# Gradient-loop products on quarters of the array, and attention by query chunk over both images

### What is the reference?

```python
# x: 16 images of 224x224; 8x8 patches -> 784 tokens of 64 features per image
h = patches(x) @ W.T + b
a = layernorm(h)
keys, queries, values = a @ Wk, a @ Wq, a @ Wv
alr = sigmoid(a @ Wlr + blr) * 0.1
def lmm(Ws, bs, x):
    for i in range(2):
        x = x + silu(x @ Ws[i] + bs[i])
    return x
# gradient over the tokens of all 16 images
loss = sum(mean((lmm(Ws, bs, keys) - values) ** 2, -1) * alr)
gWs, gbs = grad(loss, (Ws, bs))
nWs, nbs = adamw_step(Ws, gWs), adamw_step(bs, gbs)
h = h + lmm(nWs, nbs, queries)
a = layernorm(h)
# 4 query heads, 2 key heads of 16 features, rope, causal softmax within an image
a1 = a + attention(rmsnorm(a)) @ wo.T
f = rmsnorm(a1)
# 8 experts, top 2 by softmax of f @ router.T, each silu(f @ w1.T) * (f @ w3.T) @ w2.T
h = h + a1 + sum_e(weight_e * expert_e(f))
```

### What does the change do?

In the gradient loop the five products use 64x64 weights without the zero blocks. Each product becomes two matmuls on diagonally opposite quarters of the array; the weights of tokens (`w_z1`, `w_kw1`, `w_kmv`) go to the quarters off the diagonal (`other_half`, so the output halves are swapped), the others to the quarters on it (`same_half`). Products are issued in pairs, one of each kind, so that each pair covers all four quarters. A sixth product with the identity adds layer 1's silu to the error in PSUM, and VectorE's add for it goes. The order of the loop on TensorE and ScalarE is shifted to bring the pairs together.

In the attention the two images' work becomes one sequence. The pieces are ordered by image, then by query chunk (448 and 336 queries), then by key block; the maxima row of a chunk is made as soon as that chunk's maxima are known (16 fills for the first chunk), two heads by ScalarE and two by VectorE. The first 16 fills go round four PSUM banks and the remaining 64 round two.

```diff
-        fw = first("fw", [128, 7, 128])
-        w_tok, w_z1, w_kmv, w_turn, w_kw1, w_w1, w_w1t = [fw[:, k, :] for k in range(7)]
+        fw = first("fw", [128, 2, 128])
+        w_z1, w_kw1, w_kmv, w_w1t = [first(n, [128, D]) for n in ("w_z1", "w_kw1", "w_kmv", "w_w1t")]
+        w_tok, w_turn = [fw[:, k, :] for k in range(2)]
+        w_w1 = fraw[:, F_W1:F_W1 + D]
+        halves = [slice(a, a + D) for a in (0, D)]
...
-            in_turn(MEMORY_TURN, o=recall(), m=memory(0), n=memory(1), p=prepare(0), q=prepare(1), x=maxima(0))
-            in_turn(SCORE_TURN, u=shift(0), s=scores(0), x=maxima(1), t=shift(1))
-            in_turn(SCORE_TURN2, s=scores(1), a=after(0), r=route(0), w=spread(0))
-            in_turn(EXPERT_TURN, e=experts(0), a=after(1), r=route(1), v=spread(1))
-            in_turn(EXPERT_TURN2, e=experts(1), f=finish(0), g=finish(1))
+            in_turn(MEMORY_TURN, o=recall(), m=memory(0), n=memory(1), p=prepare(0), q=prepare(1))
+            in_turn(SECOND_TURN, x=maxima(), u=shift(), s=scores(), a=after(0), b=after(1), r=route(0), k=route(1),
+                    w=spread(0), v=spread(1), e=experts(0), g=experts(1), f=finish(0), h=finish(1))
...
-        RING = [[0, 1, 2, 3], [4, 5]]
+        WO_BANK = [7, 0]
         AFTER_BANK = [4, 0]
...
-        SHIFT_BANK = [6, 4]
+        CHUNK_BANK = [6, 7]
...
+            def same_half(bank, weights, moving, g, first, last):
+                for r in halves:
+                    ins = mm(P[r, bank, 0:GROUP_W[g]], weights(r), moving[r, :], start=first, stop=last)
+                return ins
+            def other_half(bank, weights, moving, g, first, last):
+                for k, r in enumerate(halves):
+                    ins = mm(P[halves[1 - k], bank, 0:GROUP_W[g]], weights[r, :], moving[r, :], start=first, stop=last)
+                return ins
...
-            product(B_Z1, w_z1, x1f[:, cols_of(0)], 0).then_inc(S["z1_ps"], 1)
+            other_half(B_Z1, w_z1, x1f[:, cols_of(0)], 0, True, True).then_inc(S["z1_ps"], 1)
             for g in range(GROUPS + 1):
                 if g < GROUPS:
-                    x = x1f[:, cols_of(g)]
+                    x, s1 = x1f[:, cols_of(g)], si1[g % 2][:, 0:GROUP_W[g]]
                     if g >= 1:
                         pe.wait_ge(S["t2_ready"], g)
-                    if g == 0:
+                    else:
                         pe.wait_ge(S["log_ready"], GROUPS)
-                    product(B_Z2, w_kw1, x, g, last=False)
-                    if g == 0:
-                        pe.wait_ge(S["x1f_ready"], GROUPS)
                 if g >= 1:
                     pe.wait_ge(S["dz2_ready"], g)
...
                     if g >= 2:
                         pe.wait_ge(S["dsum_ready"], g - 1)
-                    product(B_DA, w_w1t, dz2f[:, 0:GROUP_W[g - 1]], g - 1).then_inc(S["da_ps"], 1)
+                if g < GROUPS:
+                    other_half(B_Z2, w_kw1, x, g, True, False).then_inc(S["early_ps"], 1)
+                if g >= 1:
+                    same_half(B_DA, lambda r: w_w1t[r, :], dz2f[:, 0:GROUP_W[g - 1]], g - 1, True,
+                              True).then_inc(S["da_ps"], 1)
                     if g >= 2:
                         pe.wait_ge(S["dz_saved"], 2 * g - 3)
                     to_rows(dz2f, g - 1, B_DZ2, "dz_turned")
                 if g < GROUPS:
                     if g == 0:
-                        product(B_KMV, w_kmv, x, g).then_inc(S["kmv_ps"], 1)
+                        pe.wait_ge(S["x1f_ready"], GROUPS)
+                    else:
+                        pe.wait_ge(S["kmv_used"], g)
                     pe.wait_ge(S["si1_ready"], g + 1)
-                    product(B_Z2, w_w1, si1[g % 2][:, 0:GROUP_W[g]], g, first=False).then_inc(S["z2_ps"], 1)
+                    other_half(B_KMV, w_kmv, x, g, True, False).then_inc(S["early_ps"], 1)
+                    pe.wait_ge(S["early_ps"], 2 * g + 1)
+                    same_half(B_Z2, lambda r: w_w1[r, :], s1, g, False, True).then_inc(S["z2_ps"], 1)
                     if g >= 1:
-                        pe.wait_ge(S["kmv_used"], g)
-                        product(B_KMV, w_kmv, x, g).then_inc(S["kmv_ps"], 1)
+                        pe.wait_ge(S["xs_saved"], 2 * g)
+                    x1_to_rows(g)
                 if g >= 1:
...
                         pe.wait_ge(S["dz_saved"], 2 * g - 2)
                     to_rows(dz1f, g - 1, B_DZ1, "dz_turned")
-                if g < GROUPS:
-                    if g >= 1:
-                        pe.wait_ge(S["xs_saved"], 2 * g)
-                    x1_to_rows(g)
                 if g == 0:
                     pe.wait_ge(S["own_ready"], OWN)
...
                 if g + 1 < GROUPS:
                     pe.wait_ge(S["t1_ready"], g + 1)
-                    product(B_Z1, w_z1, x1f[:, cols_of(g + 1)], g + 1).then_inc(S["z1_ps"], 1)
+                    other_half(B_Z1, w_z1, x1f[:, cols_of(g + 1)], g + 1, True, True).then_inc(S["z1_ps"], 1)
+                if g < GROUPS:
+                    pe.wait_ge(S["early_ps"], 2 * g + 2)
+                    same_half(B_KMV, lambda r: ident[r, r], s1, g, False, True).then_inc(S["kmv_ps"], 1)
                 if g >= 1:
                     gradient(g - 1)
...
-            def maxima(i):
+            def maxima():
                 pe.wait_ge(S["qx_zero"], 2 * OWN)
                 pe.wait_ge(S["masks_ready"], 1)
-                pe.wait_ge(SP[i]["rows0_ready"], 3)
-                pe.wait_ge(SP[i]["rows1_ready"], 3)
-                ring, f = RING[i], 0
-                for qt in range(NT):
-                    for h in range(NH):
...
-                            if f >= len(ring):
-                                pe.wait_ge(S["smax_read"], FILLS * i + f + 1 - len(ring))
...
-            def shift(i):
-                pe.wait_ge(S["max_ready"], i + 1)
-                if not i:
-                    for c in range(2):
-                        pe.wait_ge(SP[1][f"rows{c}_ready"], 3)
-                for c, (t0, t1) in enumerate(CHUNKS):
-                    for t in range(t0, t1):
-                        last = mm(P[64:96, SHIFT_BANK[i] + c, (t - t0) * TP:(t - t0 + 1) * TP], mx[i][:, t, :],
-                                  ident[0:TP, 0:TP], start=True, stop=True)
-                    last.then_inc(S["mxt_ps"], 1)
-                yield
-            def scores(i):
-                if i:
-                    pe.wait_ge(S["exp_done"], 22)
+                f = 0
+                for i in range(OWN):
+                    pe.wait_ge(SP[i]["rows0_ready"], 3)
+                    pe.wait_ge(SP[i]["rows1_ready"], 3)
+                    for qt in range(NT):
+                        for h in range(NH):
+                            for k0, k1 in key_chunks(qt):
+                                if f == FIRST_FILLS:
+                                    pe.wait_ge(SP[1]["rows0_ready"], 3)
+                                    pe.wait_ge(SP[1]["rows1_ready"], 3)
+                                if fill_again(f):
+                                    pe.wait_ge(S["smax_read"], fill_again(f))
...
+            def shift():
+                for i in range(OWN):
+                    for c, (t0, t1) in enumerate(CHUNKS):
+                        if c == 0:
+                            pe.wait_ge(S["smax_read"], FILLS * i + FIRST_FILLS)
+                        else:
+                            pe.wait_ge(S["max_ready"], i + 1)
+                        if i == 0:
+                            pe.wait_ge(S["recall_silu2"], 2)
+                            for k in range(2):
+                                pe.wait_ge(SP[1][f"rows{k}_ready"], 3)
+                        else:
+                            pe.wait_ge(S["den_log"], c + 1)
+                        if i and c:
+                            pe.wait_ge(S["wo_used"], 1)
+                        for t in range(t0, t1):
+                            for r in (64, 96):
+                                last = mm(P[r:r + 32, CHUNK_BANK[c], (t - t0) * TP:(t - t0 + 1) * TP], mx[i][:, t, :],
+                                          ident[0:TP, 0:TP], start=True, stop=True)
+                        last.then_inc(S["mxt_ps"], 1)
+                        yield
+            def scores():
                 def weights(n):
-                    kb, q0, q1 = PIECES[n]
+                    i, c, kb, q0, q1 = PIECES[n]
                     for hp in range(2):
                         m = 2 * n + hp
-                        if n == 0:
-                            pe.wait_ge(S["mrow_act"], 4 * i + 2 * hp + 2)
-                            pe.wait_ge(S["mrow_dve"], 4 * i + 2 * hp + 2)
+                        if first_of_chunk(n):
+                            pe.wait_ge(S[("mrow_act", "mrow_dve")[hp]], 2 * (2 * i + c) + 2)
                         if m >= 2:
-                            pe.wait_ge(S["exp_done"], 22 * i + m - 1)
+                            pe.wait_ge(S["exp_done"], m - 1)
                         for j in range(2):
```

(161 more changed lines are left out.)

103 lines of the change are left out of this document (55 added, 48 removed).

### What did one profiled run look like?

One profiled execution on the slowest core, in us unless ns is written; L12 is line 12 of the kernel. 1 busy time (PEld: TensorE's weight loads), 2 busy tenths in 40 slices (PEclk: granted clock), 3 DMA queues, 4 the chain that ended last, 5 costly groups with the idle time before them and its releaser, 6 DMA issues.

```text
span 365.8 us, 4625 instructions; the slowest of 8 cores (357.6 to 365.8 us)
## 1 busy us (share of the span) xinstructions
PE 316.8 (87%) x1643; PEld 199.4 (55%) x1643; DVE 237.5 (65%) x477; ACT 173.3 (47%) x328; POOL 96.4 (26%) x106
## 2 busy tenths in 40 slices
PE   2999769999999999661779979997996998999996
PEld 1363426766776666521567455654554654665563
DVE  3337767888888888556797952772573767655552
ACT  1599725445444554123257024447667446434441
POOL 8001452555444445000520001121411121010210
PEclk9999989999999999975678955998989999899999
DMA  7996000000000000000000000000000000000000
GB/s 157 321 231 132 4 0 0 2 0 2 0 0 3 1 2 0 1 0 0 2 1 0 2 0 0 2 0 2 0 0 2 1 3 0 0 9 15 1 14 9
DMA packets 4438, 8.37 MB, mean 23 GB/s; under 512 B 2528, under 2 KB 3232, under 8 KB 4288
## 3 DMA queue, kind: packets, MB, share of 16 engines
q1 hardware_dynamic: 4416, 8.09, 9.2%
HBM read 7.68 MB, written 0.40 MB: 22 GB/s over the span
## 4 chain that ended last, share of the span: by engine, by line
PE 67%; DVE 19%; ACT 7%; DMA 2%; issue 2%; POOL 0%; SPq 0%; DVEq 0%; ACTq 0%
PE P L726 17%; PE P L1104 9%; PE P L775 6%; PE P L764 5%; DVE mx L1657 4%; PE P L1006 4%; PE P L1129 3%; PE P L1126 3%; PE P L963 3%; PE P L1019 3%; DMA x1f<-in_patches 2%; PE P L783 2%; PE P L712 2%; PE P L1117 1%; PE P L982 1%
## 5 line engine op out<-in xcount | busy, mean ns | idle before, releaser
L726 PE MATMUL P<-x1f,fw 128*128 128x512 f32 (+1 forms) x104 | 52.5, 590 | 3.8 <-DVE x1f L1462 1.9
L1657 DVE TENSOR_REDUCE mx<-P 112x1 f32<-112x336 f32 (+5 forms) x80 | 34.0, 479 | 12.9 <-PE P L966 9.4
L1380 ACT ACTIVATE su<-P 128x448 f32<-128x448 f32 (+3 forms) x48 | 23.8, 499 | 37.0 <-PE P L1104 34.7
L1104 PE MATMUL P<-xm,wmh 128*128 128x448 f32 (+3 forms) x96 | 36.0, 377 | 3.6 <-ACT su L1380 1.8
L1327 ACT ACTIVATE pt<-P 112x672 f32<-112x672 f32 (+3 forms) x44 | 26.2, 644 | 23.0 <-PE P L1006 22.8
L1769 DVE TENSOR_TENSOR hh<-su,P 128x448 f32<-128x448 f32 (+3 forms) x48 | 26.4, 561 | 11.8 <-ACT su L1380 10.2
L1104 PE MATMUL P<-xm,wml 128*128 128x448 f32 (+3 forms) x96 | 33.0, 346 | 0.0
L638 POOL TENSOR_SCALAR_AFFINE_SELECT pt<-pt 112x224 f32<-112x224 f32 x28 | 11.2, 407 | 77.9 <-ACT pt L1327 77.7
L963 PE MATMUL P<-kx,qx 128*112 128x336 f32 (+4 forms) x80 | 29.4, 416 | 2.0 <-DVE mx L1657 1.4
L579 POOL TENSOR_TENSOR prod<-t,si 128x512 f32<-128x512 f32 (+1 forms) x13 | 15.7, 1205 | 54.1 <-ACT t L1182 54.1
L1182 ACT ACTIVATE si<-P,fraw 128x512 f32<-128x512 f32 (+1 forms) x26 | 17.2, 663 | 21.5 <-PE P L726 21.5
(11 more groups left out here) (230 smaller groups left out, 643.2 us busy)
## 6 DMA issues: line engine op xcount, KB each, us to landing
x1f<-in_patches SPq DMA_DIRECT2D x2, 768.0 KB, 12.2
mraw<-in_w SPq DMA_DIRECT2D x2, 724.0 KB, 18.0
x1f<-in_patches SPq DMA_DIRECT2D x1, 832.0 KB, 13.9
con<-in_con SPq DMA_DIRECT2D x1, 823.0 KB, 15.4
rope<-in_rope SPq DMA_DIRECT2D x1, 588.0 KB, 16.1
x1f<-in_patches SPq DMA_DIRECT2D x1, 512.0 KB, 9.0
own<-in_own SPq DMA_DIRECT2D x1, 392.0 KB, 10.5
w<-in_w SPq DMA_DIRECT2D x1, 384.0 KB, 18.6
```

Of the source, the lines that this page charges most:

```text
L726: return mm(P[:, bank, 0:GROUP_W[g]], weights, moving, start=first, stop=last)
L1104: last = mm(P[0:m, b + n % 2, 0:width(c)], w[:, o:o + m], xm[j][:, tok_cols(c)], start=(w is wmh), stop=(w is wml))
L1380: nc.scalar.activation(su[0:r, n % 2, 0:w], P[0:r, 2 + n % 2, 0:w], ACT.Silu).then_inc(S["silu_done"], 1)
L1657: V.reduce_max(part, flat[0:TP, o:o + k1 - k0], axis=AX.X).then_inc(S["smax_read"], 1)
```

### How fast was the old version?

| what | before |
| --- | --- |
| time, median of 3 runs | 365.44 us (364.61 to 366.55) |
| span of the profiled execution, slowest core | 365.8 us (cores 357.6 to 365.8) |
| TensorE matmul busy | 316.8 us, 87%, 1643 instructions |
| VectorE busy | 237.5 us, 65% |
| ScalarE busy | 173.3 us, 47% |
| GpSimd busy | 96.4 us, 26% |
| mean granted TensorE clock, core 1 | 0.919 of full speed |

### What happened to the run time?

The edit cost 4.4% of the run time.

The changed kernel takes 381.88 us (median of 4 runs, 380.1 to 382.06), against 365.83 us before on the same chip: a ratio of 1.0435, 95% interval 1.04 to 1.0469. It is slower by some 16 us, where 348 us was forecast. The profiled execution has a span of 380.1 us. Some executions of any of these kernels are slower, at a lower clock: the ratios here leave those out, the medians do not.

What follows compares the result with a forecast made beforehand. The prediction took TensorE to set the pace in the gradient loop, and row maxima to stand alone at the attention's start. Loop and attention gains gave 365 - 8 - 9 = 348 us, range 337 to 360 us.

Steps and rivals of the forecast that it cites:

- Do four quarters overlap?: Gradient loop: if four quarters of TensorE's array overlap, three pairs cost 3.1 us instead of 4.3 us per group.
- the way to 381 us: Gradient loop: quarters not overlapping, six products at 1.03 us cost 1.9 us more per group; about 381 us; slower 0.09.
- The loop's gain: Gradient loop: 1.2 us less TensorE work per group, of which about 0.6 us counted as gain, 8 us in all.
- The other fills run beside the pieces.: Attention: 16 of 40 fills suffice before the first shifted score, where 15.9 us of maxima stood; the others run beside pieces.
- 9 us of gain forecast for the attention: Attention: 9 us from TensorE's idle time, 6 of 60 us, and its time at a lower granted clock together.
- the two banks as a reason for a smaller gain: Attention: most fills now go round two banks, so the 9 us counted is less than all that could be won.
- Steadier work, a higher clock.: Attention: steadier work may raise the granted clock of 0.81 and 0.86; counted within the 9 us.

### Why was the prediction wrong?

**The main cause.** The kernel became slower (365.8 to 381.9 us) because the new fixed order of the attention made the engines wait for each other: with the attention's part alone the kernel took 378.8 us, ratio 1.0354, and with the loop's part alone 1.0031. From the first row maximum to the first expert it took 96.0 instead of 84.3 us. Two changes of the order take back most of the loss. With two routing steps of the first image put ahead of the second image's normalisation, the ratio of the whole change fell from 1.0435 to 1.0248 (375.4 us). With, besides, at most two fills in a row beside the pieces (a fill is one block of masked scores whose row maximum VectorE reads from a PSUM bank) and each piece (the scores of a block of keys and their weighted values) split into two steps, it fell to 1.008 (370.1 us). Beside these, the gain that the loop should have brought, 2.5% of the time, was eaten by a collision of VectorE with GpSimd.

**Do four quarters overlap?** The prediction took a pair of products on four quarters of TensorE's array at 1.03 us and named their not overlapping as the way to 381 us. The time came out there by chance, for other reasons: the pairs do overlap. One pair in the changed kernel (start, duration):

```profile
108.49 0.65 PE L772 MATMUL P<-x1f,w_kmv 64*64 64x512 f32 x2
108.50 0.65 PE L766 MATMUL P<-si,fraw 64*64 64x512 f32 x2
108.97 0.60 PE L772 MATMUL P<-x1f,w_kmv 64*64 64x512 f32 x2
108.98 0.60 PE L766 MATMUL P<-si,fraw 64*64 64x512 f32 x2
109.51 1.16 PE L797 MATMUL P<-fw,x1f 128*128 128x128 f32 x8
```

All eight instructions lie between 108.49 and 109.58 us, and TensorE's next one starts at 109.51 us: 1.02 us for two products on all four quarters, against 0.86 us, counted in the same way, for one product on the full array. The forecast cost of a pair was right. The Trainium skill says that tiles "can execute LdWeights and Matmul in parallel" (TensorEngine Tiling (Array Packing), Tiling Modes); the trace agrees, with 1.02 us for two products.

**The loop's gain.** The prediction counted a gain of 0.6 us per group, 8 us in all, and took VectorE's durations as given; the loop took 109.2 us, 109.1 us before. TensorE's own work came out as forecast: where nothing held it up, a period was 7.78 us against 8.44 us. But the change also moves the activations of layer 1, and with them GpSimd's multiply, to the moment when VectorE forms the last product of the gradient. That product took 1.42 us on average instead of 0.69 us, and TensorE stood idle for 0.94 us before the matmuls that need it in nearly every period. Holding GpSimd's multiply until VectorE was done brought the product back to 0.69 us, the period to 7.78 us and the kernel from a ratio of 1.0435 to 1.0183 (373.3 us). The step that failed was to leave GpSimd out of the sum. The Trainium skill has the rule: a VectorE instruction with two SBUF inputs contends with a GpSimd instruction that reads SBUF, and one with at most one SBUF input does not, outside the two-port modes (SBUF — State Buffer, Who interferes with whom). The trace agrees: in the same loop the sum of a PSUM and an SBUF operand, `dsum`, took 0.68 us while GpSimd ran throughout (108.22 to 108.90 us, within GpSimd's 107.99 to 109.44 us).

**"The other fills run beside the pieces."** This step failed: of 9 us of gain forecast for the attention none came, and it lost 11.7 us. The early start is real: 5.95 instead of 15.90 us of maxima stand alone. But beside pieces a fill is only free if TensorE can go on after it. With three in a row on two banks it waits for VectorE to read the first: TensorE had 13 waits for row maxima, 7.2 us, against one of 1.4 us before. Two of the 13, 3.3 us, come where VectorE is busy with other steps. The prediction had the two banks as a reason for a smaller gain; together with the grouping they were a loss. The kernel before also sent 40 fills round two banks, beside pieces two at a time, and had that one wait. The early start itself is not the cause: with all 40 fills of the first image ahead of its pieces again, on four banks, the kernel still took 377.1 us, where it took 375.4 us with the early start.

**Steadier work, a higher clock.** The prediction hoped for this in its 9 us. The opposite came. The mean granted clock of the attention fell from 0.92 to 0.83, a mixture of TensorE's two levels of 1.2 and 2.4 GHz, and busy time grew by 5.2 us for nearly the same work, beside 6.5 us more of idle time. The lower level came after stretches with idle time: in the changed kernel TensorE was busy 5.58 of the 8.40 us up to 263.4 us, at the full clock, and then ran at half of it until 277.0 us. If the whole growth is the clock's, an idle microsecond there cost nearly two, an estimate from 11.7 / 6.5; no run separates the two.

**What was not looked at.** The prediction gave the order of the engines beside the pieces no cost. The program gives VectorE one fixed order, and the new order put a multiply with a late input, 5.04 us of waiting, in front of the last 2 us of the routing, which the experts need. With that routing ahead of the multiply the kernel took 375.4 instead of 381.9 us.

**What stays open.** The best of these kernels, with the routing first, the fills in pairs and the pieces split, is still 0.8% slower than before, with 86.1 us in the attention against 84.3 us. The maxima still hold TensorE up 8 times there (4.0 us), and each of four chunks now has a start and an end; how the rest divides between these was not measured, nor how the gain of the pairs divides between shorter rows of fills and split pieces. That kernel together with the later GpSimd multiply was not run; if both gains add, an estimate from the ratios is 1.008 - (1.0435 - 1.0183) = 0.983.

### What carries over to other kernels?

When work is moved beside other work in a fixed order, count for each engine what stands next behind every wait: a group of fills should not be longer than its ring of banks, and nothing that is needed soon may stand behind an instruction whose input is late. When a change shifts one engine's work in time, check what VectorE and GpSimd then do at the same moment, and which of VectorE's instructions read two operands from SBUF. A coarse merging of steps (scores and values of a piece as one) looks neutral and takes away places where small work fits; here splitting them again, together with the shorter groups, took the ratio from 1.0248 to 1.008.

### What did the runs show of the hardware?

A VectorE instruction that meets GpSimd can wait far longer than it works. In the changed kernel a scaling of 8 columns started while GpSimd ran (start, duration):

```profile
80.39 1.72 POOL L582 TENSOR_TENSOR sum<-t,si 128x512 f32<-128x512 f32 x1
80.91 1.23 DVE L1478 SCALAR_TENSOR_TENSOR wr<-rraw,lnw,wr 128x8 fp32r<-128x8 f32 x1
```

and with GpSimd's multiply later it did not (groups by line):

```profile
L1480 DVE SCALAR_TENSOR_TENSOR wr<-rraw,lnw,wr 128x8 fp32r<-128x8 f32 x1 | 0.2, 221 | 0.0
```

An instruction of 0.22 us took 1.23 us and ended 0.03 us after GpSimd's. The scaling of 362 columns grew by as much, from 0.59 to 1.60 us: GpSimd had 1.20 us left to run in both cases. The product `dz2f` above, where it had 0.98 us left, grew by 0.83 us. So what is added goes with the time that GpSimd still has to run, and not with the size of the waiting instruction. In these meetings the one that started later waited: with GpSimd's multiply held back, a scaling that started 0.22 us before it (98.41 us, core 1) took its 0.59 us, and GpSimd's multiply took 1.50 us instead of 1.27 us. That TensorE's busy time in one stage can grow at a lower clock by nearly as much as its idle time (5.2 us beside 6.5 us) was not expected either.
